# Transposing the first layer norm's output with VectorE blocks and DMAs instead of TensorE, with a new order of the loop step

### What does this kernel compute?

```python
def _layernorm(x, axis=-1, eps=1e-05):
    m = jnp.mean(x, axis=axis, keepdims=True)
    v = jnp.var(x, axis=axis, keepdims=True)
    return (x - m) / jnp.sqrt(v + eps)

def attn(x, w_attn, w_o):               # x: (8, 512, 256), window W = 128
    q, k, v = jnp.split(x @ w_attn.T, 3, axis=-1)
    q = q / W
    # each window of 128 queries sees its own and the previous window of keys
    sim = jnp.einsum('bwie,bwje->bwij', bq, bk2)
    sim = jnp.where(keep[None], sim, 0.0)
    attn = jnp.square(jax.nn.relu(sim))
    return jnp.einsum('bwij,bwje->bwie', attn, bv2).reshape(Bn, Tn, Dn) @ w_o.T

def ffn(x, w1, w2, w3):                 # w1, w2: (704, 256), w3: (256, 704)
    quantize = lambda w: jnp.clip(jnp.round(w / (jnp.mean(jnp.abs(w)) + 1e-8)), -1.0, 1.0)
    hidden = jax.nn.sigmoid(x @ quantize(w1).T) * (x @ quantize(w2).T)
    return hidden @ quantize(w3).T

x = x + attn(_layernorm(x), w_attn, w_o)
x = x + ffn(_layernorm(x), w1, w2, w3)
```

### What was edited?

For sequences 2 to 7 the first norm's output is no longer transposed by TensorE. VectorE turns 32 x 32 blocks within SBUF (`turn1`), four DMAs move the blocks to their partitions (`spread1`), ScalarE and VectorE split the result into high and low parts from SBUF (`x_high_landed`, `x_low_landed`). The second norm's transposes of sequence f move from the down chunks to the next step, behind z, into the `d_bank` banks. All up chunks stand ahead of A times U, and VectorE makes the sixth hidden product ahead of the attention add. The other engines' orders follow. TensorE and VectorE:

```diff
+            def spread1(b):
+                if not (isinstance(b, int) and b == 2):
+                    wait_alone(sp, x_lo_ready, (b - 2) * KD)
+                sp.wait_ge(turned1_ready, b - 1)
+                for q in range(4):
+                    sp.dma_start(xT_raw[:, q * D:(q + 1) * D],
+                                 turned1[32 * q:32 * q + 32, :].rearrange("c (m e) -> c m e", e=D)).then_inc(xT_landed, 16)
...
             def z_products(b):
                 x_hi, x_lo = xT_of(b)
+                if not (isinstance(b, int) and b < 2):
+                    pe.wait_ge(x_lo_ready, (b - 1) * KD)
...
-            def step(a, f, ahead, begun=False):
-                if not begun:
-                    z_products(a)
+            def step(a):
+                f = a - 1
+                z_products(a)
+                turn(f, X2T, xn2, xn2_ready)
+                u_products(a)
+                for n in (0, 1, 2):
+                    up(f, n)
+                scores(a)
+                for n in (3, 4, 5):
+                    up(f, n)
+                attend(a)
+                for n in range(NU):
+                    down(f, n)
...
-                up(f, 5)
-                if ahead:
-                    turn(a + 1, XT, xn1, xn1_ready)
-                down(f, 1)
-                down(f, 2)
-                down(f, 3)
-                if ahead:
-                    down(f, 4, (0,))
-                    turn(a, X2T, xn2, xn2_ready, (0,))
-                    down(f, 4, (1, 2))
-                    turn(a, X2T, xn2, xn2_ready, (1,))
-                    down(f, 4, (3,))
...
+            def x_high_landed(b):
+                act.wait_ge(xT_landed, (b - 1) * 64)
+                for k in range(KD):
+                    act.activation(in_order(xT_hi, k), landed_as(xT_raw, k), ACT.Copy).then_inc(x_hi_ready, 1)
...
+            def turn1(b):
+                wait_alone(dve, xn1_ready, (b + 1) * NB)
+                if not (isinstance(b, int) and b == 2):
+                    dve.wait_ge(xT_landed, (b - 2) * 64)
+                dve.transpose(turned1[:, :].rearrange("p (m g r) -> p m g r", m=4, r=32),
+                              xn1[:, :, :].rearrange("p j (k c m) -> p m (j k) c", c=32, m=4)).then_inc(turned1_ready, 1)
+            def x_low_landed(b):
+                for k in range(KD):
+                    dve.wait_ge(x_hi_ready, (b - 2) * KD + k + 1)
+                    dve.tensor_tensor(in_order(xT_lo, k), landed_as(xT_raw, k), in_order(xT_hi, k).bitcast(F32),
+                                      ALU.subtract).then_inc(x_lo_ready, 1)
...
+            def step(a):
+                f = a - 1
+                z_low(a)
+                x2_low(f)
+                stats_ahead(a + 1)
+                u_low(a)
                 hidden(f, 0)
+                normalise(a + 1, mv1, rstd1, rstd1_ready, a + 3, xn1, xn1_ready)
                 hidden(f, 1)
                 hidden(f, 2)
                 mask(a, 0)
                 mask(a, 1)
+                turn1(a + 1)
+                for n in (3, 4, 5):
+                    hidden(f, n)
+                add_attention(a)
+                norm2(a)
+                x_low_landed(a + 1)
+                add_ffn(f)
-                hidden(f, 3)
-                hidden(f, 4)
-                add_attention(a)
-                normalise(a, mv2, rstd2, rstd2_ready, a * 2 + 1, xn2, xn2_ready, (0, 1))
-                hidden(f, 5)
-                normalise(a, mv2, rstd2, rstd2_ready, a * 2 + 2, xn2, xn2_ready, (2, 3))
-                if ahead:
-                    x_low(a + 1)
-                x2_low(a)
-                add_ffn(f)
```

More of the change, by code:

```diff
@@ L40 @@
 ZT, UV, SC, YA, XT, X2T = range(6)
-A_USES = 12
 FIRST_TURNS = {(0, XT): 0, (0, ZT): 2, (0, UV): 4, (1, XT): 6, (0, SC): 8, (1, ZT): 10, (0, YA): 12, (1, UV): 14,
@@ L52, in turn_of @@
         return FIRST_TURNS[b, stage]
[L53 to L57, removed]
+    if isinstance(b, int) and (b, stage) == (last, X2T):
+        return b * 10 + 12
+    return b * 10 + {ZT: 2, X2T: 14, UV: 6, SC: 8, YA: 10}[stage]
 def highs_of(b, stage, last):
@@ L63, in highs_of @@
         return FIRST_HIGHS[b, stage]
[L64 to L68, removed]
+    if isinstance(b, int) and (b, stage) == (last, X2T):
+        return b * 6 + 8
+    return b * 6 + {ZT: 2, X2T: 10, UV: 6}[stage]
 def build(nc, x, w_attn, w_o, w1, w2, w3, out):
@@ L127, in build @@
         xn1, xn2 = sb("xn1", [P, NB, D]), sb("xn2", [P, NB, D])
+        turned1 = sb("turned1", [P, NB * D])
+        xT_raw = wat[:, 0:2 * KD, :].rearrange("p c d -> p (c d)")
         xT_hi, xT_lo = sb("xT_hi", [P, KD, T], F32R), sb("xT_lo", [P, KD, T], F32R)
@@ L172, in build @@
         stored = sem("stored")
+        turned1_ready, xT_landed = sem("turned1_ready"), sem("xT_landed")
+        x_hi_ready, x_lo_ready = sem("x_hi_ready"), sem("x_lo_ready")
         w12_copied, w3_copied = sem("w12_copied"), sem("w3_copied")
@@ L211, in bank_of @@
                 return up_bank[1][h]
-            if isinstance(b, int) and (b, stage) == (0, X2T):
+            if stage == X2T and not (isinstance(b, int) and b == B - 1):
                 return d_bank[h]
@@ L224, in low_of, with landed_as, in_order @@
             return tail_st[0:TAIL, :], hid[0:TAIL, n % 2, :], tail_hi[0:TAIL, :]
+        def landed_as(raw, k):
+            return raw[:, :].rearrange("p (q j k r) -> p k j q r", j=NB, q=4, k=KD)[:, k]
+        def in_order(t, k):
+            return t[:, k, :].rearrange("p (j q r) -> p j q r", j=NB, q=4)
         def xblk(b, j, n=1):
@@ L248, in _, with store @@
                 sp.dma_start(dst, src).then_inc(x_loaded, 16)
[L249 to L253, removed]
+            def store(b):
+                sp.wait_ge(out_ready, 2 * b + 2)
+                dst = out_dram[:, bass.ds(b, 1)].rearrange("p o j d -> p (o j) d")
+                src = xs[:, bass.ds(b * XB, XB)].rearrange("p (j d) -> p j d", j=NB)
                 sp.dma_start(dst, src).then_inc(stored, 16)
+            def spread1(b):
[5 more added lines that the diff above has]
+                                 turned1[32 * q:32 * q + 32, :].rearrange("c (m e) -> c m e", e=D)).then_inc(xT_landed, 16)
+            spread1(2)
+            store(0)
+            with sp.Fori(1, B - 2) as i:
+                spread1(i + 2)
+                store(i)
+            store(B - 2)
             for h in range(2):
@@ L271, in a_take @@
                     return bank_of(b, stage, h)
+                if stage == X2T and not (isinstance(b, int) and b == B - 1):
+                    pe.wait_ge(out_ready, (b - 1) * 2 + h + 1)
+                    return bank_of(b, stage, h)
+                if stage == UV and not (isinstance(b, int) and b < 2):
+                    pe.wait_ge(a_drained, turn_of(b, ZT, B - 1) + h + 1)
+                    return a_bank[h]
                 if isinstance(b, int) and (b, stage) == (0, SC):
@@ L307, in z_products @@
                 x_hi, x_lo = xT_of(b)
+                if not (isinstance(b, int) and b < 2):
+                    pe.wait_ge(x_lo_ready, (b - 1) * KD)
                 for m in range(KD):
-                    bk = a_take(b, ZT, m, need=XT)
+                    bk = a_take(b, ZT, m, need=XT if isinstance(b, int) and b < 2 else None)
                     ms = slice(m * P, (m + 1) * P)
@@ L464, in _, with first_step @@
             turn_ternary(range(3, len(FILLS12)))
-            def step(a, f, ahead, begun=False):
-                if not begun:
-                    z_products(a)
-                up(f, 0)
[L471 to L477, removed]
+            def first_step():
+                up(0, 0)
+                pe.wait_ge(ternary_ready, 6)
+                pe.wait_ge(below3_ready, 2)
+                turn_ternary((len(FILLS12), len(FILLS12) + 1))
+                up(0, 1)
+                turn_ternary((len(FILLS12) + 2,))
+                up(0, 2)
+                scores(1)
+                for n in (3, 4, 5):
+                    up(0, n)
+                attend(1)
+                pe.wait_ge(w3_copied, 3)
+                for n in range(NU):
+                    down(0, n)
@@ new lines, in step, with last_step @@
+            def step(a):
[9 more added lines that the diff above has]
+                attend(a)
+                for n in range(NU):
+                    down(f, n)
+            def last_step(a):
+                f = a - 1
+                z_products(a)
+                turn(f, X2T, xn2, xn2_ready)
+                u_products(a)
+                up(f, 0)
@@ L478, in step @@
                 up(f, 1)
-                if begun:
-                    turn_ternary((len(FILLS12) + 2,))
+                scores(a)
                 up(f, 2)
-                scores(a)
                 up(f, 3)
+                attend(a)
                 up(f, 4)
[L485 to L489, removed]
                 up(f, 5)
-                if ahead:
-                    turn(a + 1, XT, xn1, xn1_ready)
@@ L509, in _ @@
```

(172 more changed lines are left out.)

### Where does the old version spend its time?

How to read it: one execution, slowest core, us unless ns; L and a number is a source line. 1 busy time by engine, 2 the same in 40 slices (tenths; PEclk the granted TensorE clock), 3 DMA queues, 4 the chain that set the end, 5 groups by cost and what they waited for, 6 DMA issues and landing times.

```text
span 246.8 us, 4821 instructions
## 1 busy us (share of the span) xinstructions
PE 239.8 (97%) x1594; PEld 196.7 (80%) x1594; DVE 169.8 (69%) x376; ACT 127.0 (51%) x226; POOL 119.9 (49%) x141
## 2 busy tenths in 40 slices
PE   7899999999999999999999999999999999999994
PEld 7789877888877887779777887779777887788563
DVE  3799997677684966767684976758685874457353
ACT  2576576635346544546356444556356444644461
POOL 2622794697066613575056622585056722475250
PEclk9999999999999999999999999999999999999999
DMA  7965440000200001000200002000200002000202
GB/s 230 338 210 170 119 137 3 1 3 1 85 3 0 1 26 61 0 0 0 85 0 0 0 3 82 0 0 0 85 0 0 0 0 85 0 3 0 85 3 85
DMA packets 11307, 11.75 MB, mean 48 GB/s; under 512 B 416, under 2 KB 11040, under 8 KB 11296
## 3 DMA queue, kind: packets, MB, share of 16 engines
q1 hardware_dynamic: 10480, 10.81, 13.6%
q10 hardware_dynamic: 816, 0.79, 0.9%
HBM read 7.41 MB, written 4.19 MB: 47 GB/s over the span
## 4 chain that ended last, share of the span: by engine, by line
PE 91%; DVE 3%; DMA 2%; ACT 1%; issue 0%; SPq 0%
PE a_bank L301 35%; PE up L373 33%; PE d_bank L393 16%; PE a_bank L292 5%; DMA wat<-in_L_attn_w_attn_dram 2%; PE d_bank L416 2%; DVE above L786 1%; DVE below L786 1%; ACT x2T_hi L529 1%; DVE x2T_lo L694 1%; DVE z_lo L694 0%; ACT w12T L583 0%; PE d_bank L292 0%; PE up L292 0%; PE d_bank L408 0%
## 5 line engine op out<-in xcount | busy, mean ns | idle before, releaser
L884 POOL TENSOR_TENSOR hid_lo<-hid,hid_hi 128x512 f16<-128x512 f32 x39 | 50.7, 1301 | 89.5 <-ACT hid_hi L569 89.5
L746 DVE TENSOR_TENSOR hid<-up,gate 128x512 f32<-128x512 f32 (+1 forms) x48 | 33.0, 688 | 44.9 <-ACT gate L559 44.7
L373 PE MATMUL up<-x2T_hi,w12T 128*128 128x512 f32 x176 | 52.6, 416 | 0.8 <-ACT w12T L583 0.6
L373 PE MATMUL up<-x2T_lo,w12T 128*128 128x512 f16 (+1 forms) x176 | 46.6, 383 | 0.0
L569 ACT ACTIVATE hid_hi<-hid 128x512 fp32r<-128x512 f32 x40 | 25.2, 631 | 31.8 <-DVE hid L746 31.8
L373 PEld LDWEIGHTS up<-x2T_hi,w12T 128*128 128x128 f32 x176 | 31.2, 188 | 8.2 <-ACT w12T L583 0.8
L559 ACT ACTIVATE gate<-up 128x512 f32<-128x512 f32 x40 | 23.5, 588 | 18.9 <-PE up L373 18.8
L373 PEld LDWEIGHTS up<-x2T_lo,w12T 128*128 128x128 f16 (+1 forms) x176 | 15.8, 109 | 20.7 <-issue 11.5
L393 PE MATMUL d_bank<-w3T,hid_hi 128*128 128x256 f32 x160 | 31.7, 306 | 0.0
L688 DVE TENSOR_SCALAR xn<-xs,mv,rstd 128x256 f32 (+1 forms) x64 | 29.8, 517 | 2.5 <-POOL rstd L869 2.1
L393 PE MATMUL d_bank<-w3T,hid_lo 128*128 128x256 f16 x160 | 26.6, 276 | 0.0
(11 more groups left out here) (128 smaller groups left out, 515.5 us busy)
## 6 DMA issues: line engine op xcount, KB each, us to landing
xs<-in_L_attn_x_dram SPq DMA_DIRECT2D x7, 512.0 KB, 3.9
out_dram<-xs SPq DMA_DIRECT2D x7, 512.0 KB, 2.9
w_n<-in_L_ffn_w_dram SPq DMA_DIRECT2D x2, 640.0 KB, 6.0
w_n<-in_L_ffn_w_dram SPq DMA_DIRECT2D x1, 704.0 KB, 8.7
wat<-in_L_attn_w_attn_dram SPq DMA_DIRECT2D x1, 512.0 KB, 5.4
out_dram<-xs SPq DMA_DIRECT2D x2, 256.0 KB, 2.2
xs<-in_L_attn_x_dram ACTq DMA_DIRECT2D x1, 256.0 KB, 3.6
xs<-in_L_attn_x_dram SPq DMA_DIRECT2D x1, 256.0 KB, 3.1
```

What stands on the lines that cost most here:

```text
L373: last = pe.matmul(up_bank[n % 2][g][:, :], w[:, k, c, :], part[:, k, :], start=(lows == 0 and k == 0), stop=(lows == 1 and k == KD - 1))
L746: dve.tensor_tensor(hid[rows, n % 2, :], up_bank[n % 2][1 if n < HC else 0][rows, :], gate[rows, n % 2, :], ALU.mult).then_inc(hid_ready, 1)
L884: pool.tensor_tensor(o, i, h.bitcast(F32), ALU.subtract).then_inc(hid_lo_ready, 1)
```

### How long did it take before?

| | |
|---|---|
| median of 3 runs | 250.48 us (248.95 to 250.75) |
| profiled execution, its own time | 248.63 us |
| its span | 246.8 us |
| TensorE (PE) busy | 239.8 us, 97% of the span |
| VectorE (DVE) busy | 169.8 us, 69% |
| ScalarE (ACT) busy | 127.0 us, 51% |
| GpSimd (POOL) busy | 119.9 us, 49% |
| TensorE in the chain that ended last | 91% |
| one loop step (add of the FFN at 117.65 to the next at 145.62) | 27.97 us |

### What was expected?

VectorE's chain to x's low part was to bound the step at about 29.1 us, TensorE waiting 2 us; five loop steps +5.8, first a few tenths less, last +0.5: 250.5 + 6 = 256.5 us, range 251 to 260.5.

### What happened to the run time?

The edit cost 6.9% of the run time.

| | before | after |
|---|---|---|
| median | 249.71 us (4 runs) | 266.73 us (4 runs, 264.93 to 268.65) |
| ratio | | 1.0695, 95% interval 1.0643 to 1.0747 |
| span of the profiled execution | 246.8 us | 265.0 us |
| TensorE (PE) busy | 239.8 us, 97% | 244.1 us, 92% |
| VectorE (DVE) busy | 169.8 us, 69% | 183.1 us, 69% |

The change made the kernel 7% slower. TensorE has 48 matmuls fewer and yet is busy longer. Two lines of the page after, TensorE's busy tenths and its granted clock (PEclk, tenths of full speed, 9 for 90% or more), show both sides of that: gaps at regular distances, and slices in which the clock is not full. All four runs show such a clock: their means are 0.966 to 0.973. The waits of TensorE follow (in total, times, longest).

What follows compares the result with a forecast made beforehand.

Steps and rivals of the forecast that it cites:

- The direction and the chain: Loop step: z waits for VectorE's low part, step about 29.1 us; slower by over 1%, chance 0.72.
- The way out that the forecast named: Last three gates follow TensorE's pace, sixth hidden ends 1.7 us earlier; step 27.5 us, kernel about 248 us.
- The step that failed: First half of the loop step: second norm's transposes between z and U put the scores about 0.8 us later.
- a few tenths less, 5.8 and 0.5: Whole kernel: first step saves a few tenths, five loop steps add 5.8 us, the last gains moved transposes, +0.5.
- the size forecast for the removed work: TensorE per step: eight transposes fewer, about 0.8 us, fewer type switches perhaps 0.3; alone about 26.9 us.
- an estimate of 1 to 2 us: Block turn on VectorE: falls in the 2.15 us of idleness before the fourth hidden, so does not bound.

Runs made afterwards that it cites:

- two other orders of VectorE: Changed kernel with x's low part between the normalise's two halves, 249.25 us; or with the loop's sixth hidden behind the attention add again, 259.87 us.

### Why was the prediction wrong?

**The main cause.** In the changed kernel the next step's first product, z, waits for the low part of the turned x, and VectorE's program order puts that low part behind the second norm's normalise, on which it does not depend. TensorE stands for 1.8 to 2.6 us ahead of each z of sequences 2 to 7, 11.9 us in all, and behind five of the six waits the granted clock falls from 1.00 to a mean of 0.62 over z, which then takes 4.45 us instead of 2.89. With only that low part moved ahead of the normalise the kernel took 246.98 us, 0.988 of the kernel before, and its trace shows no such wait and a full clock.

**The direction and the chain: right.** The forecast was that VectorE's chain, and no longer TensorE's own work, would set the step: sixth hidden product, attention add, rstd, normalise, low part. Counted from the end of the scores it put the next z at 14.3 us; it came at 14.52. The run from the add to the last rstd was taken as 4.83 us and was 4.81 (147.12 to 151.93). TensorE's wait was put at 2 us per step; it is 1.79 to 1.88 in the loop. The way out that the forecast named, hidden products following each other faster, did not come: the last three start 1.87 and 2.01 us apart.

**The step that failed: the wait was charged only with its own length.** The forecast made the first half of the step, from z to the end of the scores, 0.8 us longer, for the transposes moved there: some 14.8 us against 13.98 before (27.97 less 13.99). It took 16.47 us (123.05 to 139.52), because z ran partly at the lower level of the clock (granted 0.50, 1.2 GHz): its products started 0.43 us apart instead of 0.23. That is 1.5 us for each of five z, 7.7 us in all. Where the clock did not fall, the step took 29.46 us (93.59 to 123.05) against 29.1 forecast. The kernel came out 17.0 us slower, not 6; by the two traces it is 18.2 us, of which 1.5 came up to z of sequence 2, 13.6 in the five loop steps and 3.0 behind them, where a few tenths less, 5.8 and 0.5 were forecast.

**The wait alone can do it.** In the kernel before, with nothing but a wait of 1.97 us put ahead of z, the clock fell behind two of six such waits, and z took 4.42 us there. The time was 266.51 us (one run), about 1.8 us of it from a late start ahead of the loop. Why it falls behind two of six there and five of six in the changed kernel is open; no run varied what TensorE does ahead of the wait or when the wait comes. Waits of 0.55 us and 0.94 us, in two other orders of VectorE, left the clock full in all loop steps. The Trainium skill, page "TensorE: Matmul & The Clock Gate", section "What's actually happening", says that the throttled state is the default and that activity releases it. The traces agree in this: in the loop steps of all six traces the granted clock was 1.00 except in z behind waits of 1.79 us and more, or just after such a z, and it rose again while TensorE worked without a gap.

**Smaller terms.** The first step was forecast to save a few tenths; z of sequence 2 started at 62.59 instead of 61.05, since the same wait, 2.56 us there, ends that step too. In that step the last normalise took 1.30 us and the two low parts 2.10 us, instead of 0.73 and 1.28, while GpSimd's casts of the weights ran beside them. From z of sequence 7 to the end the kernel took 49.0 us instead of 46.0, where 0.5 us more was forecast; 1.5 us of the difference is the slow z again. Without wait or slow z, in the kernel of 246.98 us, this end still took 47.4 us; TensorE waits 0.5 us in it for the second norm's low part (0.2 before), and the rest of these 1.3 us stays open.

**The gain was real, and the new order took part of it back.** TensorE alone was put at 26.9 us per step: 0.8 us less for eight transposes, 0.3 for fewer switches between the matmul types. With the low part moved ahead of the normalise the step was 27.32 us, against 27.95 before. In that step the sixth up chunk starts 0.43 us late, as its weight load waits for the fourth hidden product to free the banks; without that the step would be about 26.9 us, an estimate from the two figures, so the size forecast for the removed work fits. The forecast had no term for that wait. Behind a wait of 0.55 us ahead of z the step was 28.12 us, and the gain was gone (249.25 us in one run, against 248.78 before).

**The block turn and the DMAs did not bound anything.** The turn took 2.13 us on VectorE where an estimate of 1 to 2 us stood, and filled the idle time ahead of the fourth hidden product (2.15 us before) almost exactly; a DMA landed 2.7 us after its issue (median of 24). The same turn and DMAs are in the kernel that took 246.98 us.

### What carries over to other kernels?

When work leaves the engine that is always busy, follow the operand it will now wait for on the engine that makes it: in program order, everything ahead of that operand is in its chain, needed or not. Put the operand that the busy engine needs first ahead of independent work; here two swapped lines were worth 20 us (266.73 to 246.98). Charge a wait of about 2 us on TensorE not only with its length but also with a possible fall of the clock behind it, and read the granted clock of the stretch behind the wait before blaming the work.

### What did the runs show of the hardware?

- The same wait has two prices. Behind 1.88 us in the changed kernel z ran at full clock once (2.89 us) and at the lower level (1.2 GHz) for most of its length four times (4.40 to 4.45 us, behind waits of 1.79 to 1.88 us), in one execution. Behind 2.56 us it was slow both times that it was seen (4.44 and 4.22 us). The clock can fall well after the wait is over: in one of the two it fell 1.3 us into z, between products that followed each other without a gap.
- VectorE's normalise of two 128 x 256 f32 blocks took 0.73 us in the changed kernel, with GpSimd idle, and 1.68 us where a GpSimd subtract of 1.27 us ran beside it. With the low part ahead of the normalise, four blocks took 1.54 us where GpSimd had only a 128 x 2 rstd to make, and 2.33 us beside a GpSimd subtract of 1.35 us, in the same step. No run varied this by itself. The Trainium skill, page "VectorE: DVE Perf Modes", section "Two Vector instructions with no wait between them", calls VectorE's second read interface to SBUF shared with GpSimd; the rows agree with that, but they do not show that the normalise uses it.
- VectorE's turn of 128 x 1024 f32 took 2.08 us (median of six), about 2.0 ns for each element of a partition, while its f32 subtract within SBUF took 0.64 us for 512 (1.28 us for two of them), 1.25 ns each. Whether the stride of the turn's input plays a part was not tried.
